# W_base's turned parts awaited in the second phase, its loads and turns in another order, the last up weights by halves, the first subtractions gated

## The edit

- SyncE's wait for all turns of W_base leaves the first phase. The first users in the second phase wait instead: GpSimd and ScalarE before they write the buffers that the turns read (`value_lo(2)`, `value_hi(2)`), TensorE before `base_left(0)`.
- SyncE issues hi 0, hi 1, then the load of the first ctx tiles, then the last two W_base loads, then the turns in a new order (lo 0, lo 1, hi 2, hi 3, lo 2, hi 4, lo 3, hi 5, lo 4, hi 6, lo 5, hi 7, lo 6, lo 7). Before it was hi 0, lo 0, hi 1, the loads, lo 1, hi 2, lo 2 and so on.
- B1 is turned, rounded and subtracted in two halves. The first goes to another PSUM area and is done before the z values; the second stays where the whole was.
- GpSimd's first two `value_lo` wait for VectorE's half of the first gates.

```diff
-        w_ps = [x_half[0], x_half[1], x_half[0], x_half[1], c_ps, x_half[1]]
+        w_ps = [x_half[0], x_half[1], x_half[0], x_half[1], c_ps]
+        up_half_ps = [aim_ps[:, :], x_half[1][:, HALF:2 * HALF]]
+        half_turned, half_hi = sem("half_turned"), sem("half_hi")
...
-            for o in range(DC):
-                turn_base_hi(o)
-                if o == 1:
-                    sp.wait_ge(masked, B - 1)
-                    sp.wait_ge(proven, B - 1)
-                    load_base(6)
-                    load_base(7)
-                    sp.wait_ge(x_normed, CH * B)
-                    for h in range(CH):
-                        sp.dma_start(v_c_in[h][:, :], ctx_in[0, h * P:(h + 1) * P, :]).then_inc(q_c_loaded[h], 16)
+            turn_base_hi(0)
+            turn_base_hi(1)
+            sp.wait_ge(x_normed, CH * B)
+            for h in range(CH):
+                sp.dma_start(v_c_in[h][:, :], ctx_in[0, h * P:(h + 1) * P, :]).then_inc(q_c_loaded[h], 16)
+            sp.wait_ge(masked, B - 1)
+            sp.wait_ge(proven, B - 1)
+            load_base(6)
+            load_base(7)
+            turn_base_lo(0)
+            turn_base_lo(1)
+            turn_base_hi(2)
+            turn_base_hi(3)
+            turn_base_lo(2)
+            turn_base_hi(4)
+            for o in range(3, DC):
                 turn_base_lo(o)
-            for turned in b_hi_turned + b_lo_turned:
-                sp.wait_ge(turned, 16 * (DC // 2))
+                if o + 2 < DC:
+                    turn_base_hi(o + 2)
...
+            def hi_of_half_up(n, half):
+                dest = items[n][3]
+                act.wait_ge(half_turned, half + 1)
+                act.activation(dest("hi", half), up_half_ps[half].rearrange("p (c n) -> p c n", c=4), ACT.Copy,
+                               scale=WS).then_inc(half_hi, 1)
...
             base_hi_part(5)
+            hi_of_half_up(5, 0)
             base_hi_part(6)
...
+            hi_of_half_up(5, 1)
             base_hi_part(7)
-            hi_of_up(5)
             act.activation(warm[:, :], ones[:, 0:1], ACT.Sigmoid)
...
+            for j in range(2):
+                pe.wait_ge(aimed[j], 4 * (B // 2))
+            turn_half_up(5, 0)
             pe.wait_ge(crucial_done, DC * B)
...
                 if n == 0:
-                    turn_weights(5)
+                    turn_half_up(5, 1)
...
             lo_of_up(4)
+            lo_of_half_up(5, 0)
...
-            lo_of_up(5)
+            lo_of_half_up(5, 1)
             dve.wait_ge(z_rstd, 1)
...
             def value_lo(i):
+                if i == 2:
+                    for turned in (*env["b_hi_turned"], *env["b_lo_turned"]):
+                        pool.wait_ge(turned, 16 * (DC // 2))
...
+            pool.wait_ge(gate_half_made, 1)
             value_lo(0)
             value_lo(1)
...
             def base_left(k, *free):
+                if k == 0:
+                    for turned in (*env["b_hi_turned"], *env["b_lo_turned"]):
+                        pe.wait_ge(turned, 16 * (DC // 2))
...
             def value_hi(i):
+                if i == 2:
+
+                    for turned in (*env["b_hi_turned"], *env["b_lo_turned"]):
+                        act.wait_ge(turned, 16 * (DC // 2))
```

More of the change, by code:

```diff
@@ L85, in build_kernel @@
         v_hi_ready, v_lo_ready, k_turned = sem("v_hi_ready"), sem("v_lo_ready"), sem("k_turned")
+        b_hi_turned, b_lo_turned = sems("b_hi_turned"), sems("b_lo_turned")
         mask = sb("mask", [P, B, DC, C], U8)
@@ L203, in phase_channels @@
         b_scaled, b_hi, b_lo, b_lo_last = (sem(f"b_{n}") for n in ("scaled", "hi", "lo", "lo_last"))
-        b_hi_turned, b_lo_turned = sems("b_hi_turned"), sems("b_lo_turned")
+        b_hi_turned, b_lo_turned = env["b_hi_turned"], env["b_lo_turned"]
         b_loaded = w_loaded[0:4]
@@ L524, in turn_weights, with turn_half_up @@
                 last.then_inc(w_turned, 1)
+            def turn_half_up(n, half):
+                pe.wait_ge(w_loaded[n], items[n][4])
+                for c in range(4):
+                    last = pe.transpose(up_half_ps[half][:, c * P:(c + 1) * P],
+                                        w_in[n][:, (4 * half + c) * P:(4 * half + c + 1) * P], ident[:, :])
+                last.then_inc(half_turned, 1)
             def turn_keys(b, groups):
@@ L886, in lo_of_up, with lo_of_half_up @@
                 last.then_inc(w_split, 1)
+            def lo_of_half_up(n, half):
+                dest = items[n][3]
+                dve.wait_ge(half_hi, half + 1)
+                dve.scalar_tensor_tensor(dest("lo", half), up_half_ps[half].rearrange("p (c n) -> p c n", c=4), WS,
+                                         dest("hi", half), ALU.mult, ALU.subtract)
             first_aim(0)
```

## The computation

```python
x = x + xattn0(layernorm(x), ctx)   # masks: the 154 largest of 256 ctx values of each (batch, column)
                                    # (max, mean) maps of both parts -> conv of 7 taps -> batch norm over
                                    # everything -> sigmoid(relu) = two gates for each (batch, column)
x = x + ffn0(layernorm(x))          # low rank: router softmax, A0 (down), B0 (up)
x = x + attention(layernorm(x), ctx)
x = x + ffn1(layernorm(x))          # x @ W_base.T + b_base, and top-2 low rank: A1 (down), B1 (up)
```

## Baseline

| what | before |
|---|---|
| time, median of 3 runs (lowest, highest) | 652.12 us (651.34, 652.12) |
| profiled execution: its own time / its span | 651.51 us / 649.7 us |
| TensorE / VectorE / ScalarE / GpSimd busy | 77% / 75% / 64% / 32% |
| mean granted TensorE clock | 0.85 |
| first instruction of the second phase starts at | 241.38 us |
| TensorE busy, 180 to 242 us | 29.49 of 62 us |
| TensorE busy, 256 to 300 us, granted clock | 29.91 of 44 us, 0.79 |
| TensorE busy, 300 to 360 us, granted clock | 57.41 of 60 us, 0.97 |
| load of a 512 KB tile of x into resid, issue to landing (median) | 4.1 us |

### Its profile

One profiled execution on the slowest core, in us unless ns is written; L12 is line 12 of the kernel. 1 busy time (PEld: TensorE's weight loads), 2 busy tenths in 40 slices (PEclk: granted clock), 3 DMA queues, 4 the chain that ended last, 5 costly groups with the idle time before them and its releaser, 6 DMA issues.

```text
span 649.7 us, 10408 instructions
## 1 busy us (share of the span) xinstructions
PE 500.0 (77%) x3202; PEld 343.8 (53%) x3202; DVE 487.9 (75%) x1546; ACT 415.3 (64%) x1054; POOL 209.9 (32%) x268
## 2 busy tenths in 40 slices
PE   4544756573467213578999999999999999999996
PEld 4444756573367213445565566656556655665542
DVE  2867979997999948786887877787788777656341
ACT  4999989998999767666547645554655445323210
POOL 1103614642544442133332522522432325222220
PEclk9998657656655555888999999999999999999999
DMA  8334273123113959559779588597496694664220
GB/s 298 129 129 91 73 162 132 39 93 130 66 67 72 222 119 217 133 131 192 132 165 176 136 187 164 149 180 192 109 205 158 125 183 101 135 125 98 65 60 38
DMA packets 182482, 87.36 MB, mean 134 GB/s; under 512 B 170752, under 2 KB 170752, under 8 KB 182416
## 3 DMA queue, kind: packets, MB, share of 16 engines
q1 hardware_dynamic: 182272, 86.09, 56.4%
q10 hardware_dynamic: 144, 0.52, 0.2%
HBM read 40.45 MB, written 8.39 MB: 75 GB/s over the span
## 4 chain that ended last, share of the span: by engine, by line
PE 47%; DVE 7%; SPq 3%; DMA 3%; ACT 2%; issue 1%; POOL 0%; DVEq 0%; ACTq 0%; POOLq 0%
PE pair_ps L1009 31%; PE bank L1009 8%; PE l_small L1009 3%; PE q_small L1009 3%; DVE resid L1730 2%; DVE turned_ps L1723 2%; PE turned_ps L1343 1%; SPq L1071 1%; DMA nf_lo<-nf_lr 1%; DMA nl_lo<-nl_lr 1%; SPq L1075 1%; DMA nq_lo<-nq_lr 1%; DVE resid L1646 1%; DVE gate L1744 1%; SPq L1194 1%
## 5 line engine op out<-in xcount | busy, mean ns | idle before, releaser
L324 ACT ACTIVATE compared<-keys,lower 128x256 bf16<-128x256 f32 x256 | 126.0, 494 | 8.9 <-DVE lower L715 4.7
L1009 PE MATMUL pair_ps<-base_hi,nf_hi 128*128 128x512 f16 x256 | 97.1, 379 | 2.6 <-DVE resid L1646 2.6
L1009 PE MATMUL pair_ps<-base_lo,nf_hi 128*128 128x512 f16 x256 | 97.0, 379 | 0.0
L1009 PE MATMUL pair_ps<-base_hi,nf_lo 128*128 128x512 f16 x256 | 97.0, 379 | 0.0
L564 PE MATMUL sums_ps<-ones,xn 128*128 128x1 f32 x256 | 55.7, 352 | 32.9 <-DVEq L859 25.4
L564 PEld LDWEIGHTS sums_ps<-ones,xn 128*128 128x128 f32 x256 | 55.2, 332 | 33.5 <-issue 25.9
L1272 POOL TENSOR_TENSOR resid<-resid,bias_bc 128x1024 f32<-128x1024 f32 x16 | 37.7, 2357 | 64.1 <-ACT turned_ps L1062 63.9
L1520 ACT ACTIVATE gate<-mask,coef,dcoef 128x128 f32<-128x128 uint8 x120 | 47.6, 481 | 2.1 <-PE pair_ps L1384 2.1
L324 ACT ACTIVATION_READ_ACCUMULATOR compared<-keys,lower 128x1 f32 x256 | 47.9, 187 | 0.0
L1046 POOL TENSOR_SCALAR nf_ve<-nf_mv 128x1 f32<-128x1 f32 x16 | 3.6, 228 | 122.7 <-DVE nf_mv L1041 122.6
L1009 PEld LDWEIGHTS pair_ps<-base_hi,nf_hi 128*128 128x128 f16 x256 | 25.1, 98 | 30.4 <-DVE resid L1646 4.1
(11 more groups left out here) (288 smaller groups left out, 1459.5 us busy)
## 6 DMA issues: line engine op xcount, KB each, us to landing
x_in<-in_x_dram SPq DMA_DIRECT2D x16, 512.0 KB, 4.1
x_in<-in_ctx_dram SPq DMA_DIRECT2D x16, 512.0 KB, 4.4
resid<-in_x_dram SPq DMA_DIRECT2D x16, 512.0 KB, 4.1
out_dram<-resid SPq DMA_DIRECT2D x16, 512.0 KB, 3.0
c_in<-in_ctx_dram SPq DMA_DIRECT2D x15, 512.0 KB, 5.7
c_in<-in_L_ffn_W_base_dram SPq DMA_DIRECT2D x4, 512.0 KB, 7.0
keys<-in_L_ffn_W_base_dram SPq DMA_DIRECT2D x4, 512.0 KB, 4.9
c_in<-in_ctx_dram ACTq DMA_DIRECT2D x1, 512.0 KB, 4.8
```

Of the source, the lines that this page charges most:

```text
L324: last = act.activation(compared[b % 2][:, u, :], keys[b % 3][:, u, :], ACT.Sign, bias=lower[b % 3][:, u:u + 1], accum_out=signs[b % 3][:, ...
L1009: last = pe.matmul(acc, w, m, start=(first and n == 0), stop=(final and n == len(pairs) - 1))
```

## Measured

The edit saved 0.86% of the run time.

| | before | after |
|---|---|---|
| median of the runs timed together | 651.73 us | 645.93 us (645.1 to 647.32) |
| ratio to before, 95% interval | 1 | 0.9914 [0.9894, 0.9934] |
| profiled execution: own time / span | 651.51 / 649.7 us | 647.32 / 645.5 us |
| second phase starts at (first load of x is issued) | 241.38 us | 237.63 us |
| VectorE's sum of the maps (`maps<-part_sums`) starts at | 224.25 us | 225.02 us |

The kernel became 5.6 us faster by the ratio (0.0086 x 651.7; by the interval 4.3 to 6.9). The profiled execution after is the slowest of its four, so its span, 4.2 us shorter, shows less than the median. The mean granted clocks of 0.85 and 0.82 don't tell the two kernels apart: the timed executions of each had 0.82 to 0.86, and in the kernel before those near 0.85 were 0.7 us faster on the mean than those near 0.83.

The account below looks back on a forecast made before the run. TensorE, running nearly without a pause from about 300 us, was taken to set the end, so only starting it earlier pays. Sum: 652.1 - 5.1 - 0.4 + 1.0 = 647.6, forecast 647.4 us, range 644.0 to 650.2.

Parts of the forecast that it names:

- The bound on the multiplication: Start of the second phase: tile 0 of x takes 4.1 us to land, so the first multiplication gains 1.7 us at most.
- the second cap: Ramp of the second phase: busy DMA engines and the keys' turns holding SyncE until 254.1 let only 0.4 us through.
- the gain at the barrier: End of the first phase: no wait for landings and an earlier last issue put the barrier at about 236.3, 5.1 us earlier.
- the gain of the ramp: Start of the second phase: VectorE's gates fall from 4.77 to about 1.3 us, of which 0.4 us counts.
- the give-back: Ramp of the second phase: the last W_base turns now overlap a crowded stretch of DMA work, costing 1 us.

## Looking back

### Why the prediction was right, and which term was off

The main cause: the second phase starts 4.5 us earlier after the common part of the first phase (12.65 us after VectorE's sum of the maps instead of 17.17), and TensorE's later work, untouched, starts earlier by about as much: its first product of the second phase by 5.7 us, the last instruction by 5.0. The kernel became 5.6 us faster (ratio 0.9914, interval 0.9894 to 0.9934). Undone in two pairs, the change gave back 2.2 us (SyncE's wait put back and GpSimd's first subtractions not held) and 2.1 us (the order of loads and turns and B1 in one piece as before), each known to some 1.7 us; the remaining 1.3 us of the 5.6 these runs assign to no part, and the intervals are wide enough to hold them. The forecast was 647.4 us from 652.1, a gain of 4.7 (its sum gave 647.6, and no term stands for the 0.2 between them); measured were 645.93 us.

- *Dropping the wait for landings gains 2.3 us at the barrier.* Held in kind: the gap from the end of the last issue to the next phase fell from 2.33 to 0.66 us, that is 1.67 us, since a barrier needs some time behind the last issue, which the forecast had set at nothing. With the wait put back alone the phase started 1.66 us later, and the time rose by 1.6 us (0.9938, interval 0.9923 to 0.9953, which overlaps that of the changed kernel).
- *The last issue itself comes earlier, as B1 goes by halves and the turns don't stand behind the loads; the barrier moves by 5.1 us in all.* The last issue ended 2.85 us earlier after the common part (14.80 to 11.95), where the forecast had 2.8, and the barrier moved 4.52 (2.85 + 1.67). Undoing the halves alone or the order alone left the time where it was (0.9911 each); undoing both cost 2.1 us (0.9946). VectorE's wait for ScalarE's rounding of B1 was 3.48 us before, 0.97 with the halves alone undone, none with the order alone undone and 1.48 with both (VectorE itself came to it 1.0 us later there), so either part takes most of it. The start of the phase shifted by 0.35, by 0.78 and, with both undone, by 1.89 us; the 0.78 came of a multiplication of VectorE that took 2.03 us and not 0.29 beside a subtraction of GpSimd.
- *VectorE's four gates fall from 4.77 to 1.3 us; as tile 0 of x takes 4.1 us to land, its first multiplication gains 1.7 us at most, and as SyncE is busy with the keys' turns, 0.4 us arrive.* The gates took 1.11 us, and VectorE then waited 2.26 us for tile 0. The bound on the multiplication missed: it began 3.42 us after the start of the phase instead of 6.02, a gain of 2.60 us, as tile 0 was there 3.4 us after its issue and not 4.1. It did no harm to the sum, as the second cap was the tighter one: the first turn of the normalised tile 0 (nl_hi) was issued 12.56 us after the start of the phase instead of 13.18, 0.62 us. That cap was as described: the issue came right behind the keys' turns, while the tile had been ready 2.2 us before (ScalarE's rounding ended at 247.99, the issue came at 250.19). With GpSimd's first subtractions no longer held, and nothing else undone, nl_hi went out only 0.63 us later; with SyncE's wait put back as well it went out 2.32 us later (27.49 against 25.17), and the time rose by 2.2 us. How much of the 2.32 makes up the 2.2 isn't shown, as TensorE's first product came only 1.17 us later in that trace. The first turn of the tile goes out at the later of two moments, tile ready or keys' turns issued.
- *The last turns of W_base crowd the ramp's DMAs and take back 1.0 us.* This is the term that was mis-sized. At the keys' turns no such cost can be seen: issuing the first two of them took 7.97 us with W_base turns still under way, 6.80 us with the wait put back, but 8.19 us in the kernel before, where nothing of W_base was under way, and 6.37 us with B1 whole and turns under way. In that last trace the phase started 0.35 us later than after the change and TensorE's first product still came 1.34 us earlier; why these issues differ in length was not tried. TensorE's first product of the second phase came 5.74 us earlier after the common part (29.42 against 35.16), more than the barrier's 4.52, so up to there nothing was taken back.

Behind that product this one profiled execution lost part of its lead again. The issue of nl_hi took 2.33 us and not 1.23, the turn of the tile's other half (nl_lo) went out later behind it, and at the first product of nl_lo the lead was 4.65 us (32.68 against 37.33). Then the ramp's first up products ran at 0.63 us each and not 0.38, at the clock's lower level (0.50), which made six of them 1.27 us slower; at the next layer's statistics the lead was 3.76 us (40.56 against 44.32), and at the end of the span 4.97. TensorE had been busy for 5.85 of the ramp's first 14 us (4.08 of 14 before), all at 0.50. Of the eight traces four have the first up product at 0.61 us (the changed kernel, GpSimd's subtractions not held, the halves undone, order and halves undone) and four at 0.39 (before, the wait put back, the wait put back and the subtractions not held, the order undone). Why the level differs from one trace to the next was not tried.

In sum, the gain at the barrier was set 0.6 us too high (5.1 for 4.52), the gain of the ramp 0.2 us too low (0.4 for 0.62) and the give-back 1.0 us too high, and the forecast fell 0.9 us short of the 5.6 measured. The start's 4.52 and the ramp's 0.62 make 5.1 us, well inside the interval of 4.3 to 6.9.

### What to carry to other kernels

When two preparations run beside each other toward one barrier, undo changes in pairs as well as singly: two of these parts seemed worth nothing alone and measured 2.1 us together, though with intervals of this width more executions would be needed to tell that from a plain sum. Let the first users wait for a transfer instead of the phase that issues it, as here, where only the issues were in the way. And after freeing an engine ahead of a ramp, look at what its next input waits for; here the load of x and the turns in one issue queue took over at once and capped 2.8 us of an earlier VectorE to 0.6.

### What the runs showed of the hardware

- Four gates of VectorE (128 x 128, uint8 to f32) took 4.77 us while GpSimd subtracted and 1.11 us alone; GpSimd's two subtractions took 4.20 and 4.21 us, nearly the same in both. VectorE's multiplication, one operand in PSUM, ran beside the same GpSimd work in 1.42 us. The Trainium skill, "SBUF — State Buffer", section "SBUF: two separate sides", says that VectorE and GpSimd contend for one shared pair of ports, which is an exclusive lock and not a split of bandwidth, when VectorE's instruction is in a mode that uses two ports or has two inputs in SBUF beside a GpSimd instruction that reads SBUF. The 4.77 and 1.11 us agree with a lock, as VectorE lost 3.66 us and GpSimd nothing; that the gates ran in such a mode no row shows. A multiplication of VectorE with both inputs in SBUF (zq, 128 x 128) agrees more closely: with the order of before it began 0.24 us after a subtraction of GpSimd, took 2.03 us and not 0.29, and ended 0.15 us after that subtraction.
- One SyncE issue of a transposing DMA took 1.23 us at the least and 6.21 us behind four loads of 512 KB, another turn of the keys and the last turns of W_base; in the kernel before, with nothing of W_base under way, two such issues took 8.19 us together. So long an issue held the later ones of that engine, also one whose data was ready: the normalised tile 0, ready at 247.99, was turned from 250.19.
- The eight profiled executions, all with the same counting passes, reached the end of the first phase's common part between 223.00 and 225.78 us, so differences of 1 us between single traces mean nothing unless they are counted from a common event.
